# Reordering the program of the last stage on three engines: expert additions, exponentials, attention product and the scan of the hub windows

### What is the reference?

```python
x = x + gin(layernorm(x), adj)                    # first network, front stage
x = x + gat_moe(layernorm(x), edge_index)         # edge attention gives gates for 4 experts, top 2
x = x + dense_gat(layernorm(x), adj)              # h = xn @ W; att = softmax(where(adj > 0, e, NEG)); elu(att @ h)
x = x + moe8(layernorm(x))                        # 8 experts, top 2:
#   for e in range(8): y += cw[:, e] * (gelu(xn @ W1[e] + b1[e]) @ W2[e] + b2[e])
# x: (128, 128, 128) f32 = 128 tiles of 128 nodes; edge_index: (2, 524288)
```

### What does the change do?

On TensorE `expert(f, 0)` moves from behind `bias(0, m)` to the head of the iteration, `apply_att(t)` moves behind the first edge block and the turning of the gates, and `expert(f, 1)` moves ahead of `attend(b + 1)`. On ScalarE `expert(f, 0)` (a GELU) goes ahead of `keep_gates` and `exp_hm`, `expert(f, 7)` goes ahead of the exponentials, `exp_att` goes behind `exp_logits` and `exp_scores`, and each of the four slots of `count` takes the block before the one it took. On VectorE `choose(f)` goes ahead of `elu(t)`, and the additions of experts 0 and 1 go ahead of `attend(b + 1)` and `norms(t)`. The helpers `counts` and `hots_of_rest` only gather code that stood inline.

```diff
@@ -1888,46 +1888,43 @@
                                    start=True, stop=True)
                 mm.then_inc(logit_done, 1)
 
+            def counts(i, quarter):
+                if i < 1:
+                    for n in (2 * quarter, 2 * quarter + 1):
+                        count_rest(8 * i + 8 + n)
+
             look_up(0)
             for i in range(-1, LAST):
                 b, m, t, f = 4 * i + 2, i - QUAD, i - QUAD - 1, i - QUAD - 2
                 if i == QUAD:
                     pe.wait_ge(weights, 208)
+                expert(f, 0)
+                attend(b)
+                counts(i, 0)
+                turn_gates(0, m)
                 apply_att(t)
-                turn_gates(0, m)
-                attend(b)
-                if i < 1:
-                    for n in (0, 1):
-                        count_rest(8 * i + 8 + n)
                 bias(0, m)
-
-                expert(f, 0)
+                expert(f, 1)
+
                 attend(b + 1)
-                if i < 1:
-                    for n in (2, 3):
-                        count_rest(8 * i + 8 + n)
-                expert(f, 1)
+                counts(i, 1)
                 turn_gates(1, f)
-
                 expert(f, 2)
                 turn_x2(t)
                 expert(f, 3)
                 logits(t)
+
                 attend(b + 2)
-                if i < 1:
-                    for n in (4, 5):
-                        count_rest(8 * i + 8 + n)
+                counts(i, 2)
                 expert(f, 4)
                 turn_x(m)
                 bias(1, f)
-
                 expert(f, 5)
                 project(m)
                 expert(f, 6)
+
                 attend(b + 3)
-                if i < 1:
-                    for n in (6, 7):
-                        count_rest(8 * i + 8 + n)
+                counts(i, 3)
                 expert(f, 7)
                 turn_att(m)
 
@@ -2027,31 +2024,30 @@
                 b = 4 * i + 2
                 m, t, f = i - QUAD, i - QUAD - 1, i - QUAD - 2
                 keep_att(t)
+                expert(f, 0)
+                count(b - 1)
                 keep_gates(0, m)
                 exp_hm(t)
-                count(b)
-
-                expert(f, 0)
                 expert(f, 1)
                 keep_gates(1, f)
-                count(b + 1)
+                count(b)
 
                 expert(f, 2)
                 keep_x2(t)
                 expert(f, 3)
                 expert(f, 4)
                 keep_x(m)
-                count(b + 2)
+                count(b + 1)
 
                 expert(f, 5)
                 keep_h(m)
                 expert(f, 6)
-                exp_att(m)
+                expert(f, 7)
                 exp_logits(t)
                 if i % QUAD == QUAD - 1 and 0 <= i < groups:
                     exp_scores(i // QUAD)
-                expert(f, 7)
-                count(b + 3)
+                exp_att(m)
+                count(b + 2)
 
         @block.vector
         def _(v):
@@ -2097,6 +2093,12 @@
                     ins = v.tensor_tensor(rest_hots[n % 2][:, u, :, :], over(iota_b[:, :].unsqueeze(1), S),
                                           over(no[:, RC * n:RC * n + RC].unsqueeze(2), S), ALU.is_equal)
                 ins.then_inc(rest_ready, 1)
+
+            def hots_of_rest(i, quarter):
+
+                if i < 1:
+                    for n in (2 * quarter, 2 * quarter + 1):
+                        rest_hots_of(8 * i + 8 + n)
 
             def scores(q):
 
@@ -2284,30 +2286,24 @@
                 if has_block(b + 1):
                     lows(b + 1, min(TB, tiles - b - 1))
                 attend(b)
-                if i < 1:
-                    for n in (0, 1):
-                        rest_hots_of(8 * i + 8 + n)
+                hots_of_rest(i, 0)
                 expert(0, m, 0)
+                choose(f)
                 elu(t)
                 expert(0, m, 1)
-                choose(f)
                 expert(0, m, 2)
+                expert(1, f, 0)
 
                 attend(b + 1)
-                if i < 1:
-                    for n in (2, 3):
-                        rest_hots_of(8 * i + 8 + n)
+                hots_of_rest(i, 1)
                 expert(0, m, 3)
                 bias(0, m)
                 end_elu(t)
+                expert(1, f, 1)
                 norms(t)
-                expert(1, f, 0)
-                expert(1, f, 1)
 
                 attend(b + 2)
-                if i < 1:
-                    for n in (4, 5):
-                        rest_hots_of(8 * i + 8 + n)
+                hots_of_rest(i, 2)
                 expert(1, f, 2)
                 shift(t)
                 expert(1, f, 3)
@@ -2316,9 +2312,7 @@
                 expert(1, f, 4)
 
                 attend(b + 3)
-                if i < 1:
-                    for n in (6, 7):
-                        rest_hots_of(8 * i + 8 + n)
+                hots_of_rest(i, 3)
                 if i == 0:
                     v.wait_ge(rest_used, P // RC)
                     v.tensor_tensor(more_hub[:, :], more_hub[:, :], b_b[:, 0:tiles], ALU.add).then_inc(rest_counted, 1)
```

### What does the profiler show before the change?

The page is one execution under the profiler, slowest core; times in us unless marked ns, Lnnn a source line. Parts: engine busy times, 40 slices in busy tenths (PEclk is TensorE's granted clock), DMA queues, the critical chain, the costliest instruction groups (busy, mean ns, idle before and its releaser), DMA issues.

```text
span 3331.4 us, 49166 instructions
## 1 busy us (share of the span) xinstructions
PE 2470.9 (74%) x15405; PEld 1845.9 (55%) x15406; DVE 2653.5 (80%) x7580; ACT 1732.3 (52%) x3052; POOL 1168.5 (35%) x1204
## 2 busy tenths in 40 slices
PE   1788888888888872212887877787778778787889
PEld 0566656666666651112565655565556556565666
DVE  7878778878677745667888889988988898899864
ACT  0556556666566640122555564556555555556544
POOL 0000000000000002677776665666665656566100
PEclk9899999999899985555788888888887988898899
DMA  2011111111111011433333333333333233333200
GB/s 92 29 46 50 45 48 45 51 42 42 39 51 39 36 60 51 98 70 77 86 72 83 78 88 71 82 81 85 75 68 92 67 87 71 91 70 85 60 13 10
DMA packets 228557, 210.50 MB, mean 63 GB/s; under 512 B 70780, under 2 KB 160584, under 8 KB 227656
## 3 DMA queue, kind: packets, MB, share of 16 engines
q1 hardware_dynamic: 190008, 190.83, 19.2%
q0 software_dynamic: 37280, 14.38, 4.5%
q10 hardware_dynamic: 1008, 2.15, 0.2%
HBM read 159.49 MB, written 47.74 MB: 62 GB/s over the span
## 4 chain that ended last, share of the span: by engine, by line
DVE 28%; PE 18%; issue 6%; POOL 6%; ACT 0%; DVEq 0%; DMA 0%; POOLq 0%
PE lay_b_y L1797 9%; DVE keep_x L2171 7%; PE lay_b_z L1788 6%; POOL lay_got L1751 6%; DVE lay_xn L2206 2%; DVE lay_stats L2195 2%; DVE lay_oh L1062 1%; DVE lay_oht L2076 1%; PE lay_b_g L1887 1%; DVE lay_left L1074 1%; DVE lay_parts L1073 1%; DVE lay_parts L1075 1%; PE lay_b_att L1765 1%; DVE lay_parts L1076 1%; DVE lay_msg L1070 1%
## 5 line engine op out<-in xcount | busy, mean ns | idle before, releaser
L1751 POOL DMA_INDIRECT lay_got<-node_table,lay_idx x1152 | 1145.2, 994 | 612.6 <-issue 321.5
L1797 PEld LDWEIGHTS lay_b_y<-lay_w,lay_hid 128*128 128x128 f32 x4096 | 527.3, 202 | 212.3 <-issue 168.7
L1797 PE MATMUL lay_b_y<-lay_w,lay_hid 128*128 128x128 f32 x4096 | 531.4, 286 | 60.0 <-DVE keep_x L2171 60.0
L1788 PE MATMUL lay_b_z<-lay_xin,lay_w 128*128 128x512 f32 x1024 | 559.4, 673 | 1.4 <-ACT lay_hid L1942 1.4
L1942 ACT ACTIVATE lay_hid<-lay_b_z,lay_b 128x512 f32<-128x512 f32 x512 | 337.9, 683 | 351.3 <-PE lay_b_z L1788 350.2
L886 POOL MEMSET find_no_src<- 128x9 int32 x1 | 0.1, 107 | 1237.1 <-POOLq L48 1237.1
L2171 DVE SCALAR_TENSOR_TENSOR keep_x<-lay_b_y,lay_gates,keep_x 128x128 f32<-128x128 f32 x1024 | 287.2, 342 | 133.6 <-PE lay_b_y L1797 127.7
L2020 ACT ACTIVATE lay_unused<-lay_hub_wide,lay_halves 128x1152 bf16<-128x1152 uint16 x256 | 320.0, 1250 | 107.9 <-DMA lay_hub_wide<-sorted_dst 103.5
L468 PE MATMUL front_b_h<-front_xt,front_m 128*128 128x512 f32 x512 | 269.2, 656 | 59.8 <-ACT front_act_m L578 31.4
L224 DVE TENSOR_TENSOR sort_keys<-sort_keys 128x1024 f32<-128x1024 f32 (+2 forms) x182 | 257.3, 1414 | 42.4 <-ACT sort_keys L546 39.9
L1788 PEld LDWEIGHTS lay_b_z<-lay_xin,lay_w 128*128 128x128 f32 x1024 | 196.7, 214 | 156.1 <-issue 145.5
(11 more groups left out here) (399 smaller groups left out, 4366.1 us busy)
## 6 DMA issues: line engine op xcount, KB each, us to landing
lay_wide<-sorted_dst SPq DMA_DIRECT2D x128, 288.0 KB
lay_hub_wide<-sorted_dst SPq DMA_DIRECT2D x128, 288.0 KB, 3.5
made<-front_y SPq DMA_DIRECT2D x128, 256.0 KB, 2.0
lay_y<-made SPq DMA_DIRECT2D x32, 1024.0 KB
lay_got<-node_table,lay_idx POOLq DMA_INDIRECT x1152
front_adj<-in_adj SPq DMA_DIRECT2D x32, 256.0 KB, 3.0
keep_x<-in_x SPq DMA_DIRECT2D x32, 256.0 KB, 3.3
lay_adj<-in_adj SPq DMA_DIRECT2D x32, 256.0 KB, 4.1
```

The costliest lines, as they stand in the source:

```text
L1751: pool.indirect_dma_start(out=got[:, b % RING, c, :], out_offset=None, in_=table, in_offset=bass.IndirectOffsetOnAxis(ap=idx[:, b % AHEAD, ...
L1788: pe.matmul(b_z[c][:, :], w1[:, e, P * c:P * c + P], flat(xin[g % 2][:, :, :]), start=True, stop=True).then_inc(z_done, 1)
L1797: mm = pe.matmul(b_y[n % 2][:, P * j:P * j + P], hid[n % 2][:, c, P * j:P * j + P], w2[:, e * HK + c, :], start=(c == 0), stop=(c == HK - 1))
```

### How long did it take before?

| | |
|---|---|
| median of 3 runs | 3333.35 us (3320.09 to 3339.69) |
| profiled execution | 3333.08 us, span 3331.4 us |
| VectorE (DVE) busy | 2653.5 us, 80% |
| TensorE (PE) busy | 2470.9 us, 74% |
| ScalarE (ACT) busy | 1732.3 us, 52% |
| GpSimd (POOL) busy | 1168.5 us, 35% |
| 1700 to 3100 us, DVE idle before additions, for PE | 66.3 us, 25 waits |
| 2400 to 2500 us | DVE 88.56%, PE 77.30%, ACT 55.11% busy, PE clock granted 0.90 |

### Did it help?

Slower: a run takes 1.7% more time than it did.

The changed kernel takes 3386.91 us (median, 3384.24 to 3389.93) against 3332.36 us for the kernel before in the same rounds: a ratio of 1.017, 95% interval 1.0155 to 1.0185. It is 54.6 us slower.

What follows compares the result with a forecast made beforehand. VectorE was taken to set the pace, waiting for TensorE only in iterations without scores. 3333 us plus 65 us for scores waiting on the late count, less 13 us for earlier second halves, gave 3385 us, range 3355 to 3412 us.

Steps and rivals of the forecast that it cites:

- a loss of 65 us: Iterations with scores: new wait for the late count, 62 us over 14 with experts plus 3 us for one in the ramp.
- a gain of 13 us: Iterations without scores: their PE-bound second half starts up to 1 us earlier, about 13 us over 13 of them.
- the wait for the logits: VectorE in the kernel before: 19.1 us over all; 0.8 us a time was taken off the scores' 5.2 us delay.
- The main cause: VectorE's scores need block b + 1, now counted behind the keeping of the turned x; they start 5.2 us later, 4.4 us net.
- no slack: VectorE in iterations with scores waits for nobody, so it cannot take up the scores' later start of 4.4 us.
- The net price of a wait: Before the scores: 8.0 us behind the one-hots instead of 2.8, 5.2 us later, less 0.8 for the logits: 4.4 us.
- The gain of about 1 us in an iteration without scores: TensorE's third-block look-up loses its 1.2 us lateness, so the PE-bound second half starts up to 1 us earlier.
- the same work on the same engine: VectorE's additions moved ahead of the norms: the first half of an iteration is VectorE's and keeps its length.
- The strongest way to the other side: TensorE runs so far ahead that both VectorE waits vanish, 85 us against 65: 3313 us; faster by over 0.5% had 0.06.

### Why was the prediction right, and which of its terms were mis-sized?

**The time is right because errors of size cancel.** Forecast were 3385 us, from a loss of 65 us and a gain of 13 us. Measured were 3386.9 us. Counted iteration by iteration against the kernel before, whose profiled span is 52.9 us shorter, the loss was 70.3 us (62.1 us in 13 iterations with scores, 4.2 us in an earlier one, in which the experts have not begun, and 4.0 us at the end, where the last scores lie), the gain was 21.9 us in 13 iterations without scores, and 4.5 us came elsewhere, which the forecast had at nothing. That the forecast lies within 2 us of the measured time is luck; that it saw the wait of the scores for the late count is not.

Runs of their own split it otherwise: with the counts alone put back the kernel takes 3301.6 us, so the shift of the counts costs 85 us and the rest gains 31 us. The forecast took the wait for the logits, 14 times 0.8 us, off its loss; but that wait is gone with the counts put back too, so these runs have it in the gain. Counted as they count, the forecast has a loss of 76 us and a gain of 24 us, 9 and 7 us too small.

**The main cause, that the scores wait for a count that comes a slot later, is shown.** ScalarE's slots of the hub counts each took the block before the one they took, so the block that the scores need last was counted behind the keeping of the turned x, and that waits for TensorE's expert 4. In the changed kernel VectorE waits 15 times, 82.0 us in all, before the first instruction of the scores, where it waited never before. With the counts alone put back the kernel takes 3301.6 us instead of 3386.9; with the counts alone moved, in the kernel before, it takes 3442.7 instead of about 3333. Iterations with scores went from 58.6 to 63.9 us. The Trainium skill says, in "Trainium Architecture — The Big Picture", section "Inside one NeuronCore", that the engines each have an instruction stream of their own and synchronize only through semaphores. The trace agrees: in the changed kernel ScalarE is busy 51% of the span, and VectorE still waits 5.53 us for one scan that stands in the wrong place of ScalarE's program.

**That VectorE had no slack there is right.** In iterations with scores between 1700 and 3100 us it had waited for an expert product once, 0.5 us; a wait of 5.5 us before the scores lengthened the usual iteration by 5.2 us.

**The net price of a wait was a little too small.** The forecast took 8.0 us from look-up to the end of the count, less the 2.8 us at which the scores began anyway, 5.2 us, and then 0.8 us off for the logits that VectorE waited for anyway: 4.4 us. In the changed kernel the scores start 8.15 us behind the one-hots (2509.76 against 2501.61), 5.3 us later than before. The 0.8 us was the mean of 24 waits; in iterations with scores the mean is 0.7 us, and the usual 0.2 us of it lies already within the 2.8 us:

```profile
2468.06 0.19 DVE L2253 TENSOR_TENSOR lay_gates<-lay_b_g,lay_gb 128x32 f32<-128x32 f32 x1 [0.18 <-PE lay_b_g L1887]
```

So 0.5 us was to be taken off and 4.8 us were left, which is what the 13 iterations with scores grew by on average, from 59.25 to 64.02 us. The earlier iteration, in which the experts have not begun, grew by 4.2 us and not by 3.

**The gain of about 1 us in an iteration without scores is right, and it is not all of the gain.** The usual ones went from 53.9 to 52.8 us, 14 us over 13 of them. The look-up of the third block started 0.06 us after its one-hots instead of 1.2 us, and the first of VectorE's two waits for expert products became shorter by 0.9 us; the first row is of the kernel before, the second of the changed one:

```profile
2418.65 1.12 DVE L2171 SCALAR_TENSOR_TENSOR keep_x<-lay_b_y,lay_gates,keep_x 128x128 f32<-128x128 f32 x4 [2.81 <-PE lay_b_y L1797]
```

```profile
2453.35 1.12 DVE L2173 SCALAR_TENSOR_TENSOR keep_x<-lay_b_y,lay_gates,keep_x 128x128 f32<-128x128 f32 x4 [1.95 <-PE lay_b_y L1797]
```

What the forecast left out are slow iterations of the kernel before: from 1700 us on three without scores took 56.5 to 56.8 us, and four with scores 60.2 to 61.1 us. These seven hold 16 of the 19.1 us for which VectorE waited for the logits. In one of them TensorE multiplies expert 2, after a wait of 3.53 us for VectorE's addition, at half clock, 3.76 us for sixteen products, and VectorE waits 2.8 us for the logits. Another iteration has the same wait and 2.02 us for the same products, and 0.2 us for the logits. With the new order and the counts back no iteration without scores takes over 52.9 us from 1700 us on, and none with scores over 58.6 us.

**That the moved additions are "the same work on the same engine", and so leave the first half its length, holds only with TensorE's new order.** With both, the one-hots of the third block are ready about 32.4 us after the start of an iteration, as before. With VectorE's new order alone the kernel takes 3466.5 us: VectorE then waits, 4.8 us in one iteration, ahead of the norms for a product that TensorE makes later in its old order. With TensorE's and ScalarE's new orders, the counts in their old slots and VectorE's old order it takes 3455.0 us: TensorE waits 4.1 us in every iteration for the addition behind the norms. The forecast laid the gain to TensorE's order; it belongs to the two together.

**The strongest way to the other side did not come about.** It was that TensorE runs so far ahead that VectorE's waits for it vanish, 85 us. The wait for the logits did, 19.1 us but for 0.2; that for expert products went only from 66.3 us (1700 to 3100 us) to 58.9 us (1700 to 3150 us). In an iteration without scores the first of the two went from 2.81 to 1.95 us and the second stayed at 2.67 us.

**The order of the GELU and the exponentials, which the forecast left out of its sum, is worth nothing here.** With them put back beside the counts the kernel takes 3298.6 us against 3301.6 us.

### What carries over to other kernels?

When hand-ordered programs of several engines are shifted against each other, list for each wait the exact item that it needs and the slot that makes it, and look first at the waits that only some iterations have: here one of them, in every second iteration, cost 85 us and hid a gain of 31 us. Two engines that hand products and sums to each other must be reordered together; either half alone lost over 100 us. Look at the slow iterations too, and not only at a usual one: here seven of 24 held 16 of the 19.1 us of one wait, and the new order took them away.

### What did the runs show of the hardware?

**Behind a wait of 3.5 us TensorE ran at half clock in some iterations, and not in others.** The rows are of the kernel before, the first in the iteration that begins at 2380.65 us and takes 53.9 us, the others in the one that begins at 2493.08 us and takes 56.5 us:

```profile
2407.30 2.02 PE L1797 MATMUL lay_b_y<-lay_w,lay_hid 128*128 128x128 f32 x16 [3.54 <-DVE keep_x L2171]
...
2512.11 1.95 PE L1797 MATMUL lay_b_y<-lay_w,lay_hid 128*128 128x128 f32 x16
...
2519.75 3.76 PE L1797 MATMUL lay_b_y<-lay_w,lay_hid 128*128 128x128 f32 x16 [3.53 <-DVE keep_x L2171]
```

Sixteen such products take 1.95 us ahead of the second wait, at a granted clock of 1.00 (2.4 GHz), and 3.76 us behind it, at 0.50 (1.2 GHz); the logits of that iteration come 2.65 us later than in the other. Behind the wait of 3.54 us two iterations earlier they took 2.02 us at 1.00, so such a wait is followed by the lower clock in some iterations only. The granted clock over 1700 to 3100 us is 0.88 before, 0.90 with the counts back, 0.84 with VectorE's new order alone, and 0.85 with TensorE's and ScalarE's new orders and VectorE's old one.

**A change of ScalarE's table costs its load and no more here.** The timeline of the changed kernel, from a copy to the first GELU behind it:

```profile
2471.68 0.57 ACT L1962 ACTIVATE lay_att_t<-lay_b_g 128x512 f32<-128x512 f32 x1
...
2472.28 1.28 ACT L1939 ACT_TABLE_LOAD   x1
...
2473.57 1.27 ACT L1939 ACTIVATE lay_hid<-lay_b_z,lay_b 128x512 f32<-128x512 f32 x2
```

The copy ends at 2472.25 us and the GELU starts at 2473.57 us, 1.32 us apart. The Trainium skill, "ScalarE: Activation LUTs", section "What ACT_TABLE_LOAD costs", gives about 1283 ns for the load and a drain of about 1380 ns on top of it for every switch to a different set. The trace has the load to the nanosecond (1283 ns mean), but the 1.32 us leave no room for the drain, and the measurement decides. In 103 of the 125 switches of the last stage it is under 1.4 us from the end of the instruction ahead to the start of the one behind. The last stage has 123 loads before and 125 after, so putting a GELU ahead of the exponentials saved none.
